# Experts' weights split on GpSimd, query and key product one slot later, second FFN in blocks of 128 rows

## What was changed

- The experts' weights: the subtraction of the last rows (`last_e`) and the low part (`low_e`) go from VectorE to GpSimd, and the slots of most weight steps behind them are later. In the first FFN's preparation, the prefix sums stand before the down product and the placing before the residual, within the same slots.
- In the attention the product for queries and keys and its silu come one slot later.
- The second FFN's experts get their rows in blocks of 128 instead of 256. A tile is still 256 rows, and takes two consecutive blocks, which may belong to two experts. The number of blocks is 2 x cap / 128 + 7, rounded up to whole tiles; so 44 and 28 tiles in place of 47 and 31. SyncE loads a tile with two register loads and two DMAs, and TensorE loads two registers for the weights: the second block's behind the up products of the slot before (for a group's first tile at once), the first block's where the one was loaded before. The first FFN keeps blocks of 256 rows.
- The tables have the width that each group needs. The buffers that empty an expert's rest are filled in pieces of 128 rows.

```diff
+BLOCK = [256, 128]
+NBMAX = 88
...
     def __init__(self, k, f, batches, first_tile):
         self.k, self.f, self.batches = k, f, batches
         self.cap = len(batches) * N
-        self.stride = self.cap + ST
+        self.block = BLOCK[f]
+        self.stride = self.cap + self.block
         self.width = XW if f else D
-        self.n_tiles = 2 * self.cap // ST + E - 1
+
+        full, parts = 2 * self.cap // self.block, ST // self.block
+        self.n_tiles = -(-(full + E - 1) // parts)
+        self.n_blocks = self.n_tiles * parts
+        self.n_spare = self.n_blocks - full
         self.spare = E * self.stride
-        self.rows = self.spare + (E - 1) * ST
+        self.rows = self.spare + self.n_spare * self.block
         self.first_tile = first_tile
         self.first_of_next = f * B + batches[-1] + 1
...
          third=11, shift=11, first_a=11, silu=12, times_a=12, rest=12, third_b=13, act_a=13, softmax=13, times_b=13,
-         act_b=14, order=14, rank=15, select=16, down=17, prefix=17, residual=18, place=18,
+         act_b=14, order=14, rank=15, select=16, prefix=17, down=17, place=18, residual=18,
          weights=19),
...
-ATT = dict(stats=-22, rstd=-18, root=-17, norm0=-14, norm1=-13, turn0=-12, split0=-11, turn1=-10, split1=-9, qk=-8,
-           silu_qk=-7, make_q0=-5, make_k0=-5, v0=-4, low_q0=-4, low_k0=-4, silu_v0=-3, split_v0=-3, make_k1=-3, gate0=-2,
+ATT = dict(stats=-22, rstd=-18, root=-17, norm0=-14, norm1=-13, turn0=-12, split0=-11, turn1=-10, split1=-9, qk=-7,
+           silu_qk=-6, make_q0=-5, make_k0=-5, v0=-4, low_q0=-4, low_k0=-4, silu_v0=-3, split_v0=-3, make_k1=-3, gate0=-2,
...
-WEIGHTS = dict(last_a=0, high_a=1, low_a=3, last_e=6, high_e=8, high_down=10, low_e=12, norm_s=15, fold_s=16, bias_s=17, high_s=18, low_s=22)
+WEIGHTS = dict(last_a=0, high_a=1, low_a=3, last_e=6, high_e=10, low_e=12, high_down=14, norm_s=20, fold_s=21, bias_s=22, high_s=23, low_s=27)
...
+        def loaded_by(f, at):
+            n, k = 0, (BASE[f] + at) % 4
+            for g, j in TILES[0] + TILES[1][:at + 1] if f else TILES[0][:at + 1]:
+                if (g.f * BASE[1] + g.first_tile + j) % 4 == k:
+                    n += 16 * (ST // g.block)
+            return n
...
+            def load_weights_at(g, j, n, k):
+                parts = ST // g.block
+                if k < parts:
+                    at = g.n_blocks + parts * j + k
+                    at_weights[n, k] = pe.value_load(tab[g.k][0:1, at:at + 1], min_val=0, max_val=(E - 1) * EW)
...
-                        pe.wait_ge(loaded[n % 4], 16 * (n // 4 + 1))
+                        pe.wait_ge(loaded[n % 4], loaded_by(f, s))
...
-                        w = at_weights[n] = pe.value_load(tab[g.k][0:1, NTMAX + j:NTMAX + j + 1],
-                                                          min_val=0, max_val=(E - 1) * EW)
+                        if j == 0:
+                            load_weights_at(g, j, n, 1)
+                        load_weights_at(g, j, n, 0)
                         for k in range(2):
+                            w = at_weights[n, k if ST // g.block == 2 else 0]
                             o = u.t[:, k * HALF:k * HALF + UP]
                             xh, xl = tile(es_h[n % 2], k), tile(es_l[n % 2], k)
                             mm(o, xh, wb[:, bass.ds(w, UP)], start=True, stop=False)
                             mm(o, xl, wb[:, bass.ds(w, UP)], start=False, stop=False)
                             last = mm(o, xh, wb[:, bass.ds(w + W_UL, UP)], start=False, stop=True)
                     last.then_inc(u.full, 1)
+                if 0 <= s - 1 < len(tiles):
+                    g, j = tiles[s - 1]
+                    if j:
+                        load_weights_at(g, j, BASE[f] + s - 1, 1)
                 if 0 <= s - 5 < len(tiles):
                     n = BASE[f] + s - 5
                     pe.wait_ge(hs_done, n + 1)
                     use["ht", n] = turn(take_turn(f), hs[n % 2], 3)
                 if 0 <= s - 7 < len(tiles):
                     n = BASE[f] + s - 7
-                    w = at_weights.pop(n)
+                    g, _ = tiles[s - 7]
                     if s == 7:
                         pe.wait_ge(w_hi, 3)
                     before = use["ht", n]
                     pe.wait_ge(before.free, before.freed)
                     u = use["y", n] = take_turn(f)
                     for k in range(2):
+                        w = at_weights[n, k if ST // g.block == 2 else 0]
                         mm(tile(u.t, k), tile(ht[n % 2], k), wd[:, bass.ds(w + W_A, D)], start=True, stop=False)
                         last = mm(tile(u.t, k), tile(ht[n % 2], 2), wd[:, bass.ds(w + W_B + k * D, D)],
                                   start=False, stop=True)
...
-                    act.wait_ge(moved, 2)
+                    act.wait_ge(moved_e, 1)
...
-                elif name == "last_e":
-                    dve.wait_ge(we_loaded, 32)
-                    v.tensor_tensor(re[:], re[:], le[:], ALU.subtract).then_inc(moved, 1)
-                elif name == "low_e":
-                    dve.wait_ge(w_hi, 2)
-                    low(columns(W_UL, UP), re[:].rearrange("p (e w) -> p e w", w=UP), columns(0, UP)).then_inc(we_ready, 1)
...
-                pass
+                if name == "last_e":
+                    pool.wait_ge(we_loaded, 32)
+                    gp.tensor_tensor(re[:], re[:], le[:], ALU.subtract).then_inc(moved_e, 1)
+                elif name == "low_e":
+                    pool.wait_ge(w_hi, 2)
+                    gp.tensor_tensor(columns(W_UL, UP), re[:].rearrange("p (e w) -> p e w", w=UP), columns(0, UP).bitcast(F32),
+                                     ALU.subtract).then_inc(we_ready, 1)
...
                 for e in range(E):
-                    at = 2 * NTMAX + e
-                    first = sp.value_load(tab[g.k][0:1, at:at + 1], min_val=0, max_val=g.rows - ST)
+                    at = 2 * g.n_blocks + e
+                    first = sp.value_load(tab[g.k][0:1, at:at + 1], min_val=0, max_val=g.rows - g.block)
                     if g.f:
-                        sp.dma_start(xs[g.k][bass.ds(first, ST), :], empty[e * ST:(e + 1) * ST, :]).then_inc(zero_done, 16)
+                        sp.dma_start(xs[g.k][bass.ds(first, g.block), :], empty[e * g.block:(e + 1) * g.block, :]).then_inc(zero_done, 16)
                     else:
-                        sp.dma_start(slot_rows(xs[g.k], first), zero[:]).then_inc(zero_done, 16)
+                        sp.dma_start(xs[g.k][bass.ds(first, g.block), :].rearrange("(k p) d -> p k d", p=P),
+                                     zero[:].unsqueeze(1).to_broadcast([P, g.block // P, D])).then_inc(zero_done, 16)
...
-                first = sp.value_load(tab[g.k][0:1, j:j + 1], min_val=0, max_val=g.rows - ST)
-                sp.dma_start(xld[n % 4][:, 0:2 * g.width], slot_rows(xs[g.k], first)).then_inc(loaded[n % 4], 16)
+                parts = ST // g.block
+                for k in range(parts):
+                    first = sp.value_load(tab[g.k][0:1, parts * j + k:parts * j + k + 1], min_val=0, max_val=g.rows - g.block)
+                    width = ST // parts // P * g.width
+                    sp.dma_start(xld[n % 4][:, k * width:(k + 1) * width], block_rows(xs[g.k], first, g.block)).then_inc(loaded[n % 4], 16)
```

More of the change, by code:

```diff
@@ L41 @@
 GROUPS = [[[0, 1, 2, 3], [4, 5, 6, 7]], [[0, 1, 2, 3, 4], [5, 6, 7]]]
-NTMAX = 48
+BLOCK = [256, 128]
+NBMAX = 88
 K_ID, K_MARGIN, K_ONES, K_E, K_J = 0, P, P + E * E, P + E * E + E, P + E * E + 2 * E
-K_STEP = K_J + NTMAX
+K_STEP = K_J + NBMAX
 K_TOKEN = K_STEP + KT * E
@@ L80 @@
 GMAX = max(len(g.batches) for g in GS)
-TRASH, N_EMPTY = 2 * GMAX * N, (2 * E - 1) * ST
+TRASH, N_EMPTY = 2 * GMAX * N, max((E + g.n_spare) * g.block for g in GS if g.f)
+assert max(g.n_blocks for g in GS) <= NBMAX
 TILES = [[(g, j) for g in GS if g.f == f for j in range(g.n_tiles)] for f in range(2)]
@@ L306, in build @@
         tri, ones = sb("tri", [P, P], F32R), sb("ones", [P, P], F32R)
-        zero = sb("zero", [P, ST])
+        zero = sb("zero", [P, D])
         ident, margin = const[:, K_ID:K_ID + P], const[:, K_MARGIN:K_MARGIN + E * E]
@@ L334, in build @@
         shift = sb("shift", [P, 2 * max(len(g.batches) for g in GS if g.f == 0) * KT])
-        ev, lv = sb("ev", [1, NTMAX]), sb("lv", [1, NTMAX])
-        tab = [sb(f"tab{g.k}", [1, 2 * NTMAX + E], I32) for g in GS]
+        tab = [sb(f"tab{g.k}", [1, 2 * g.n_blocks + E], I32) for g in GS]
         sa, sbf = sb("sa", [P, N]), sb("sbf", [P, N])
@@ L339, in build @@
         here = top[0]
-        ge, gt_ = sb("ge", [1, NTMAX * E]), sb("gt_", [1, NTMAX * E])
-        ms = sb("ms", [P, 2, GMAX * KT * E])
+        ge, gt_, ev, lv = [], [], [], []
+        for f in range(2):
+            top[0] = here
+            n = max(g.n_blocks for g in GS if g.f == f)
+            ge.append(sb(f"ge{f}", [1, n * E]))
+            gt_.append(sb(f"gt_{f}", [1, n * E]))
```

(45 more changed lines are left out.)

## The computation

```python
def _expert(x, w1, b1, w3, b3, w2, b2):
    h = silu((x @ w1 + b1) * (x @ w3 + b3))        # w1, w3: 128 x 176, w2: 176 x 128
    return h @ w2 + b2

def _L0_ffn_ref(x, ...):                            # 8 experts, 2 for each token, and a shared one
    scores = softmax(xf @ gate_w.T)
    _, idx = top_k(scores + gate_b, 2)
    rw = zeros.at[token, idx].add(scores at idx)
    return sum over e of rw[:, e] * _expert(xf, e) + _expert(xf, shared)

def _L0_attn_ref(x, ...):
    v, gate = split(silu(xn @ W_hidden + b_hidden))
    q, k = silu(xn @ W_qk + b_qk) * os_weight + os_bias
    attn = square(relu(q @ k.T / n))
    return ((attn @ v) * gate) @ W_out + b_out

x = x + 0.5 * _L0_ffn_ref(layernorm(x))
x = x + _L0_attn_ref(layernorm(x))
x = x + 0.5 * _L0_ffn_ref(layernorm(x))
```

## Baseline

| what | value |
|---|---|
| time, median of 3 (lowest to highest) | 1124.31 us (1121.58 to 1124.97) |
| the profiled execution: time, span | 1123.53 us, 1121.7 us |
| busy: TensorE, VectorE, ScalarE, GpSimd | 959.5, 799.8, 643.4, 545.2 us |
| TensorE busy in 0 to 150 us (preparation, first FFN) | 82.83 us |
| in 150 to 420 us (mostly experts, first FFN) | 250.76 us |
| in 420 to 845 us (attention) | 410.95 us |
| in 845 to 1080 us (experts, second FFN) | 214.00 us |
| GpSimd busy in 845 to 1080 us | 164.08 us |

### Profiler output for the unedited kernel

The page is one execution under the profiler, slowest core; times in us unless marked ns, Lnnn a source line. Parts: engine busy times, 40 slices in busy tenths (PEclk is TensorE's granted clock), DMA queues, the critical chain, the costliest instruction groups (busy, mean ns, idle before and its releaser), DMA issues.

```text
span 1121.7 us, 20999 instructions
## 1 busy us (share of the span) xinstructions
PE 959.5 (86%) x6008; PEld 856.3 (76%) x6008; DVE 799.8 (71%) x2461; ACT 643.4 (57%) x1219; POOL 545.2 (49%) x552
## 2 busy tenths in 40 slices
PE   2756579989999899999999999999998988799940
PEld 1546468989998777877878787878878888799940
DVE  5887888665578677798887878786667765455853
ACT  4222146546776678576767676867455555477720
POOL 1177655540277437760505050505052677777772
PEclk9877799999999999999999999999899999899985
DMA  9311233234455211110101010101212333433765
GB/s 373 123 47 53 88 89 105 93 118 135 125 166 147 74 43 45 50 38 3 38 3 37 1 39 1 39 1 39 58 44 58 84 92 87 126 111 109 235 200 188
DMA packets 65150, 98.24 MB, mean 88 GB/s; under 512 B 14000, under 2 KB 48432, under 8 KB 64368
## 3 DMA queue, kind: packets, MB, share of 16 engines
q1 hardware_dynamic: 47760, 61.34, 17.7%
q0 software_dynamic: 17280, 35.56, 10.1%
HBM read 51.36 MB, written 49.48 MB: 90 GB/s over the span
## 4 chain that ended last, share of the span: by engine, by line
PE 64%; DVE 17%; issue 7%; ACT 5%; POOL 3%; DMA 2%; SPq 2%; POOLq 0%; DVEq 0%; ACTq 0%
PE accs L509 4%; PE rp L509 4%; PE rp L623 4%; PE accs L511 4%; PE accs L510 4%; PE rp L510 4%; PE rp L511 4%; PE rp L625 4%; PE rp L624 4%; PE m L515 3%; PE rp L567 3%; PE rp L568 3%; PE rp L613 3%; POOL ys L1388 3%; PE accs L641 3%
## 5 line engine op out<-in xcount | busy, mean ns | idle before, releaser
L1364 POOL DMA_INDIRECT xs<-xn,idx x256 | 259.2, 1013 | 378.8 <-DVE idx L1111 278.0
L1409 POOL DMA_INDIRECT yg<-ys,row x128 | 131.7, 1029 | 113.2 <-DMA ys<-yo 66.9
L1388 POOL DMA_INDIRECT ys<-v_lf,ids x156 | 150.9, 967 | 65.1 <-issue 43.6
L1215 DVE TENSOR_TENSOR es_l<-rp,es_h 128x256 fp32r<-128x256 f32 x156 | 65.9, 422 | 119.3 <-ACT u L817 118.9
L898 ACT ACTIVATE ua<-rp 128x1024 f32<-128x1024 f32 x64 | 65.5, 1024 | 119.6 <-PE rp L511 118.6
L623 PE MATMUL rp<-wb,es_h 128*128 x312 | 115.3, 369 | 9.4 <-issue 7.7
L808 ACT ACTIVATE es_h<-rp 128x256 fp32r<-128x256 f32 x156 | 59.6, 383 | 107.5 <-PE rp L625 101.8
L509 PE MATMUL accs<-a_h,v_h 128*128 128x512 f32 x256 | 105.6, 413 | 6.4 <-DVE gate L1324 4.5
L511 PE MATMUL accs<-a_l,v_h 128*128 128x512 f32 x256 | 102.7, 401 | 0.0
L510 PE MATMUL accs<-a_h,v_l 128*128 128x512 f32 x256 | 102.4, 400 | 0.0
L625 PE MATMUL rp<-wb,es_h 128*128 x312 | 101.9, 327 | 0.0
(11 more groups left out here) (211 smaller groups left out, 2848.5 us busy)
## 6 DMA issues: line engine op xcount, KB each, us to landing
xld<-xs SPq DMA_DIRECT2D x78, 130.0 KB
xld<-xs SPq DMA_DIRECT2D x78, 128.0 KB
ys<-yo SPq DMA_DIRECT2D x78, 128.0 KB, 2.1
yz<-ys SPq DMA_DIRECT2D x32, 256.0 KB, 4.3
X<-x SPq DMA_DIRECT2D x8, 512.0 KB, 16.6
xs<-xn,idx POOLq DMA_INDIRECT x256
out<-X SPq DMA_DIRECT2D x16, 256.0 KB, 3.1
ys<-v_lf,ids POOLq DMA_INDIRECT x156, 2.5
```

The costliest lines, as they stand in the source:

```text
L1364: gp.indirect_dma_start(out=xs[g.k], out_offset=at, in_=xn_tile(i, t, g.width), in_offset=None)\
L1388: gp.indirect_dma_start(out=ys[TILES[f][m][0].k], out_offset=at, in_=tile(leaving(m), k), in_offset=None)\
L1409: gp.indirect_dma_start(out=yg[:, at % 4, q, j, :], out_offset=None, in_=ys[g.k], in_offset=place)\
```

## Forecast, written ahead of the run

The prediction took GpSimd's scatters to bound the tail and a chain through VectorE the start of the first FFN's preparation. It summed 1124.3 - 15.2 - 7 to about 1102 and predicted 1102.5 us, range 1095 to 1112.

## Measured

Run time stayed within half a per cent, up by 0.36%.

| what | before | changed |
|---|---|---|
| time, median (lowest to highest) | 1123.44 us (1119.75 to 1128.98), 20 runs | 1128.19 us (1122.31 to 1133.24), 20 runs |
| profiled execution: time, span | 1123.53 us, 1121.7 us | 1124.80 us, 1122.9 us |

The ratio is 1.0036, with a 95% interval of 1.0022 to 1.0051: slower by 0.36%. The profiled execution of the changed kernel is one of its quicker ones, 3.4 us under the median; the traces show where time moved, and how much each part is worth is taken from the timed ratios.

What follows compares the result with a forecast made beforehand.

Steps and rivals of the forecast that it cites:

- twelve scatters fewer: Second FFN's tail: six tiles fewer with blocks of 128 rows, 12 x 1.265 = 15.2 us off GpSimd's saturated stretch.
- later query and key product: Attention: moving it one slot later is worth little, as TensorE's largest wait is 4.5 us in all; entered as 0.
- the term for the start: First FFN's preparation: VectorE's chain loses two operations of 3.09 and 3.08 us; 6 to 8 us gained, say 7.
- The prediction's rival: Attention: keys made too late stall each of eight batches one slot; 26 us back, about 1129 us; slower given 0.04.
- GpSimd for the limit of the tail: Tail, 871.94 to 1102.98 us: GpSimd issues scatters 1.265 us apart; TensorE runs up to eight tiles ahead.
- the double register loads would not reach the end: Second FFN: double register loads and SyncE's issues eat into its 1.6 us of wait per tile without reaching the end.

## Looking back

### Why the prediction was wrong

The prediction was 1102.5 us, from 15.2 us for twelve scatters fewer in the tail, 7 us at the start, and 0 for the later query and key product. Measured were 1128.2 us against 1123.4, slower by 0.36%.

The main cause is the query and key product of the attention, moved one slot later. It alone makes the kernel before 1.03% slower (0.68 to 1.38), about 12 us, and with it alone undone the changed kernel is 0.44% faster than the kernel before (0.22 to 0.66). Without it there would have been a gain of about 5 us, a quarter of the 22 us forecast. Of the 26 us between the sum of the forecast and the time, this step makes 9 to 12, a second register load about 6, and the term for the start about 6. These come from separate timings, each good to 2 to 4 us, so the few us that remain are not told apart from noise.

- The prediction entered 0 for the later query and key product, since TensorE's largest wait in the attention was 4.5 us. This step failed, and it decided the sign. The wait for the gate product was 4.5 us because that product's six matmuls stood in front of it. Moved by one slot, they left TensorE with nothing to do while VectorE multiplied the accumulators by the gate, and the wait became 18.2 us; in the kernel before with this step alone it was 18.0, and back in the old slot 4.4. A wait of 3.7 us in front of the product went away with the move, so that all waits of TensorE grew by some 8 us with this step alone. The timed 9 to 12 us are a little more; that TensorE's clock makes the rest is not shown, since its mean from 420 to 845 us is 0.98 with and without the step.
- The prediction's rival was that each batch stalls by a slot because the keys come too late, for 26 us and a time of 1129 us. The time was nearly this, from the right part, but by another mechanism and by luck: no wait for keys shows among TensorE's waits in the attention, the step costs 9 to 12 us and not 26, and the sum came out near only because the two gains forecast beside it were too large as well.
- The prediction took GpSimd for the limit of the tail (the stretch in which it sends out the rows and results of the second FFN, one scatter after another) and twelve scatters fewer for 15.2 us. The count and the reading of GpSimd were right: with one register load a tile on TensorE the stretch from the first result scatter to the end fell from 264.2 to 248.6 us. What failed is the step that the double register loads would not reach the end. The second load holds TensorE's sequencer for 0.64 us, the slot grew from 2.42 to 2.70 us, beyond GpSimd's 2.53 for two scatters, and TensorE became the limit: the stretch took 256.7 us in the changed kernel. Leaving the second load out gave 0.52%, 6 us. I had checked SyncE's queue for room and not TensorE's.
- The prediction took 7 us for the start, since VectorE loses two operations of 3.1 us there. This term was mis-sized: the kernel with only the weights' part of the change (their two operations on GpSimd, the later weight steps, the other order in the preparation, the tables' widths) was 0.09% faster than before, 1 us, with an interval from 0.29% faster to 0.11% slower. GpSimd needs 6.1 us for each, ScalarE's copy started at 21.61 us in place of 18.70, and an operation of VectorE of 0.17 us lasted 6.20 us beside the second one. In three of the five traces with this start an operation of 0.34 us lasted over 6.1 us beside the first one as well: with the product in its old slot, the lead over the kernel before at the attention's start was 1.2 us in such a trace, and 5.3 us in one where nothing was held beside the first. With both operations back on VectorE, in the later slots, the changed kernel is about 4 us slower (0.33%, with intervals that overlap), so the move is probably worth something there; what takes it back in the timed median is not shown.
- What stays open: the timed value of the blocks of 128 rows is 0.96%, 11 us, when the query and key product is late, and 0.9991 - 0.9956 = 0.35%, 4 us, when it is in its old slot. In the traces the stretch from the first result scatter to the end is shorter by 7.4 us in the first case and by 10.7 in the second, but the four kernels with blocks of 128 rows take 81.6 to 83.1 us from the seventh attention batch's first gate product to the first tile of the second FFN, and the four with blocks of 256 rows 78.5 to 78.9. VectorE's four table operations there, 0.55 us each before and 0.87 now, are 1.3 us of that. The rest was not tried.

### What to carry to other kernels

A small wait beside a piece of work does not tell what moving that work costs: look at what stands in front of the wait, and ask what the engine would do in that time without it; here the wait went from 4.5 to 18 us when six matmuls no longer stood in front of it. When a saving makes one engine cheaper, compare every other engine's period with the new limit, its sequencer included: GpSimd at 2.53 us a tile left TensorE, at 2.42, a room of only 0.11 us, and one register load of 0.64 us went past it. Moving work from VectorE to GpSimd counts at GpSimd's duration, here twice VectorE's, and with what VectorE cannot do meanwhile. A single trace can lie to one side: the same start gave a lead of 5.3 us in one and 1.2 us in another.

### What the runs showed of the hardware

- A VectorE operation on 128 x 8 float32 from two SBUF operands, 0.17 us by itself, took 6.20 us (24.25 to 30.45 us) beside a float32 subtraction of 128 x 2816 on GpSimd (24.24 to 30.42 us); in four other kernels with that subtraction on GpSimd it took 6.18 to 6.20 us, and in the three with the subtraction on VectorE there was no such stretch. The Trainium skill, in "SBUF — State Buffer", section "SBUF: two separate sides", calls the port pair of VectorE and GpSimd an exclusive lock that is held for a whole instruction, also against a VectorE operation with two SBUF inputs; the trace agrees. Operations with one tensor input and column scalars were held here too: one on 128 x 127, 0.34 us by itself, took 6.14 to 6.23 us in three traces.
- The same float32 subtraction of 128 x 2816 takes 6.1 to 6.2 us on GpSimd and 3.1 us on VectorE.
- A register load on TensorE's queue takes its sequencer 0.64 us. One in a slot of 2.4 us cost nothing that could be seen, two made the slot shown 0.28 us longer.
- After a stand of 3.5 us TensorE's granted clock was 0.51 of full (1.2 GHz, the lower level) for 3.4 us, and a matmul of 512 columns took 0.63 us in place of 0.39. The mean granted clock of the whole attention was 0.98 with the longer waits and without them.
